# A fused metaformer block: raw weight loads on another queue, statistics in two halves, and the Silu's table

## The chip, the cores and the metric

The kernel runs on one core of a Trainium2 chip. The metric is the device time of one execution in microseconds. The core's engines are TensorE (PE; PEld is its weight load), VectorE (DVE), ScalarE (ACT), GpSimd (POOL) and SyncE (SP). SPq, ACTq and POOLq are the queues on which these issue DMAs.

## The reference

Two layers are applied to an image tensor of 16 x 256 x 16 x 16 (float32), which is 4096 tokens of 256 channels:

```python
x = x + L0_conv(ln_c(x))            # means, maxima, sigmoid gates, group norms
t = tokens(x)
t = t + L0_ffn(ln_t(t))             # mixture of 8 experts, top 2, hidden 512: silu(x w1) * (x w3), then w2
x = image(t)
x = x + weight @ ln_c(x) + bias     # L1_conv: a 1x1 convolution
t = tokens(x)
# L1_ffn: mixture of 8 experts, top 2, hidden 1024
router = softmax(ln_t(t) @ gate_w + gate_b);  scores, idx = top_k(router, 2)
for i in range(8):
    h = silu(xf @ w1[i] + b1[i])
    out += (h @ w2[i] + b2[i]) * comb[:, i:i + 1]
```

In the kernel the second mixture's w1, b1, w2, b2 are called v1, b1, v2, b2. "f = 0" is the first mixture, "f = 1" the second.

## The kernel before

Each engine has a program of its own, in an order written by hand, and the programs meet at semaphores. The order of the stages is: layer 0's convolution and the first routing (to about 302 us), the first experts (to about 600), the 1x1 convolution with its two normalizations and the second routing (to about 723), the second experts (to about 1115), and the tail that turns the tokens back into images.

**Experts.** Routing gives each expert a list of tokens, padded to tiles of 256, in all 35 tiles for each mixture here. `edges[e]` is the first tile of expert e, and every engine has a loop with run-time bounds per expert (`Fori(edges[e], edges[e + 1])`). GpSimd fetches the rows of a tile with an indirect DMA (`fetch`, L530), SyncE turns them with a DMA transpose (`turn_rows`, L419) into one of four buffers, TensorE multiplies up (`up`, L830) and down (`down0` L845 for f = 0, `down1` L857 for f = 1), and GpSimd adds the result rows into `rows_y` with an indirect DMA (`put`, L583). For f = 1 a tile goes so: ScalarE applies Silu to the four halves of the hidden layer (L1157), two activations each; VectorE splits each half into a high and a low float16 part (L1698, L1701); TensorE's down part needs the low part of each half; VectorE adds the bias b2 (L1713) once the put of the tile before has landed (`y_free`); ScalarE scales the rows by the routing weight (L1172), and GpSimd puts them. For f = 0, ScalarE's Silus are L1152, one for each quarter.

**Raw weights.** The second mixture's weights of an expert are 2 MB in float32. `load_raw(e)` issues four DMAs of 512 KB (L320, L323) into one of three buffers (`raw_v[e % 3]`); the buffers of experts 1 and 2 lie where the first mixture's w2 lies. ScalarE (L1109) and VectorE (L1594) split them into float16 parts in small pieces, one per tile, while the expert before is at work (`loop_highs`, `loop_lows`); VectorE does what is left at the expert's boundary (`rest_of`, L1621, L1626). `part_lo` counts the pieces. All loads are issued by SyncE: expert 0's at the start of the first experts' stage, those of 1 and 2 behind the tokens' return, expert 3's and then 4 to 7 between the transposes of the second stage.

**The stage between the experts.** SyncE loads the tokens back in eight DMAs (`load_tokens`, L395), with the load of the bias rows (L392) behind the fourth. VectorE takes statistics of all 32 token blocks (`result_stats`, L1391), then a chain of small operations with one square root on ScalarE (`deviations(2)`, L1216 to L1229, with `deviation(2)` at L942), then the results of eight image pairs (`result(i)`, L1402, L1408), with the statistics' chain of the second normalization for the first half of the pairs between results 3 and 4 (`deviations(3, .., 0)`). The convolution itself runs on TensorE (`mix_channels`, L912) on the tokens that it has turned (L903); ScalarE copies those from the banks (`result_columns`, L1016); the banks of a pair are free again when VectorE has added its result (`conv_added`). GpSimd adds the bias rows to the tokens (`add_bias`, L640). ScalarE normalizes the rows (`result_rows`, L1026, L1030) and VectorE makes their low parts (`result_lows`, L1415). Then comes the routing.

**Start of a stage of experts.** GpSimd makes three fetches of a tile each (`first_fetch`), then loads the gate's bias (f = 0, 2 KB) or b2 for all partitions (f = 1, `b2_all`, 1 MB, L574). The third fetch waits until VectorE has weighed tile 0 (`pick_weights`, L1666, L1669). ScalarE applies a Silu to a spare column (L1141) ahead of its loop.

## Time and profile before

| | |
|---|---|
| median of 3 runs | 1150.86 us (1150.52 to 1151.33) |
| the profiled execution, its own time | 1151.33 us |
| its span in the trace | 1149.6 us |
| PE busy | 878.1 us (76%) |
| DVE busy | 750.4 us (65%) |
| ACT busy | 575.9 us (50%) |
| POOL busy | 503.5 us (44%) |
| DMA | 152.24 MB, mean 132 GB/s |

The times in the trace are microseconds from the span's start. A timeline row has the start, the duration (from the first to the last of merged instructions), the engine, the line in the kernel, the operation, what it writes and reads, and in brackets the idle time of the engine just before it and what ended it. A wait that is put down to "issue" is for nothing that the profile shows. The shares of busy time are means over stages with different limits, so they don't say what a change in one stage is worth.

### The profile page before, as it was taken

The numbers are of one execution on the slowest core, as the hardware profiler recorded it, in microseconds if no ns is written. First come the engines' busy times: TensorE is split into PE (matmuls) and PEld (weight loads), VectorE is DVE, ScalarE is ACT, GpSimd is POOL, SyncE is SP. The second block draws the span as 40 slices with busy tenths as digits, with TensorE's granted clock in tenths as the row PEclk, the third lists the DMA queues.
The fourth block names the chain that finished last, engine by engine and source line by source line (L and its number), as shares of the span: only waits on it lengthen the run. The fifth ranks groups of instructions, "written<-read, shape, count | busy, mean of one in ns | idle before, by whom it ended". The sixth has DMA issues, their size and how long they took to land.

```text
span 1149.6 us, 25137 instructions
## 1 busy us (share of the span) xinstructions
PE 878.1 (76%) x7033; PEld 740.0 (64%) x7033; DVE 750.4 (65%) x1814; ACT 575.9 (50%) x1246; POOL 503.5 (44%) x412
## 2 busy tenths in 40 slices
PE   5321085874499999999964826599999999999975
PEld 4201064861288888888853712488888888888863
DVE  5899878999544444444446799466766767766540
ACT  4538266884245445444451466354564554655433
POOL 1198000000247667666661410354655655656640
PEclk8655599895599999999996965799999999999996
DMA  8248265784255565555659136656555464434438
GB/s 266 74 146 296 105 199 195 244 282 116 49 135 105 97 101 99 98 101 96 102 91 297 38 110 157 120 127 142 120 101 143 73 146 78 69 73 78 74 59 292
DMA packets 196629, 152.24 MB, mean 132 GB/s; under 512 B 97056, under 2 KB 181480, under 8 KB 196456
## 3 DMA queue, kind: packets, MB, share of 16 engines
q1 hardware_dynamic: 156536, 108.48, 33.1%
q0 software_dynamic: 27472, 38.97, 20.5%
q10 hardware_dynamic: 12576, 4.26, 1.4%
q8 instruction: 20, 0.33, 0.1%
q14 instruction: 25, 0.20, 0.1%
HBM read 92.35 MB, written 39.91 MB: 115 GB/s over the span
## 4 chain that ended last, share of the span: by engine, by line
PE 35%; DMA 25%; DVE 18%; issue 11%; SPq 4%; ACT 3%; DVEq 1%; POOL 1%; ACTq 1%; POOLq 0%
PE bank L857 14%; PE bank L830 12%; DMA columns<-region 8%; DMA region<-rows_x,region 8%; SPq L419 3%; DMA rows_y<-region 3%; PE bank L912 2%; DVE columns L1296 2%; DVE region L1275 2%; DMA tok<-rows_y 2%; DVE region L1273 2%; PE bank L734 2%; DMA wreg<-in_L_ffn_w_dram 1%; DVE wreg L261 1%; PE bank L812 1%
## 5 line engine op out<-in xcount | busy, mean ns | idle before, releaser
L830 PE MATMUL bank<-columns,wreg 128*128 x3360 | 382.8, 274 | 26.9 <-DMA columns<-region 26.8
L830 PEld LDWEIGHTS bank<-columns,wreg 128*128 128x128 f16 x3360 | 330.2, 98 | 68.9 <-issue 28.5
L583 POOL DMA_INDIRECT rows_y<-region x140 | 242.0, 1729 | 161.0 <-ACT region L1172 99.2
L530 POOL DMA_INDIRECT region<-rows_x,region x148 | 155.9, 1053 | 252.2 <-DVE region L1572 141.4
L857 PE MATMUL bank<-wreg,region 128*128 128x256 f16 x1680 | 189.2, 273 | 10.4 <-DVE region L1701 10.3
L857 PEld LDWEIGHTS bank<-wreg,region 128*128 128x128 f16 x1680 | 163.5, 98 | 32.1 <-DVE region L1701 13.4
L1157 ACT ACTIVATE region<-bank,b_t,wreg 128x256 f32<-128x256 f32 x280 | 137.3, 558 | 25.9 <-PE bank L830 25.5
L1706 DVE TENSOR_TENSOR region<-region 128x256 f16<-128x256 f32 x140 | 50.1, 420 | 107.2 <-ACT region L1164 107.2
L1172 ACT ACTIVATE region<-region 128x256 f32<-128x256 f32 x70 | 31.7, 500 | 163.4 <-DVE region L1713 163.4
L1701 DVE SCALAR_TENSOR_TENSOR region<-region,wreg 128x512 f16<-128x512 f32 x140 | 105.2, 751 | 5.0
L845 PE MATMUL bank<-wreg,region 128*128 (+1 forms) x864 | 100.2, 273 | 1.9 <-ACT region L1164 1.9
L1698 DVE TENSOR_SCALAR region<-region,wreg 128x512 f16<-128x512 f32 x140 | 70.5, 503 | 41.5 <-ACT region L1157 41.5
L1152 ACT ACTIVATE region<-bank,fac 128x256 f32<-128x256 f32 x140 | 62.7, 473 | 62.6 <-PE bank L830 61.8
L845 PEld LDWEIGHTS bank<-wreg,region 128*128 128x128 f16 x864 | 84.4, 98 | 12.0 <-ACT region L1164 2.2
L1134 ACT ACTIVATE region<-bank,region 128x256 f32 x72 | 30.2, 470 | 100.5 <-DMA rows_y<-region 83.8
L790 PE MATMUL bank<-columns 128*128 128x160 f16 x128 | 38.7, 313 | 32.6 <-DVE columns L1546 28.2
L1695 DVE SCALAR_TENSOR_TENSOR region<-bank,fac,region 128x256 f32<-128x256 f32 x140 | 58.9, 477 | 7.0 <-ACT region L1152 7.0
L1713 DVE SCALAR_TENSOR_TENSOR region<-bank,wreg,region 128x512 f32<-128x512 f32 x35 | 26.3, 751 | 55.9 <-PE bank L857 38.9
L578 POOL COPY region<-routed 128x4 uint32 x70 | 59.9, 855 | 4.8 <-DMA region<-rows_x,region 3.0
L968 ACT ACTIVATE wreg<-wreg 128x1024 f32<-128x1024 f32 x56 | 58.5, 1051 | 2.0 <-DMA wreg<-in_L_ffn_w_dram 1.6
L1594 DVE SCALAR_TENSOR_TENSOR wreg<-wreg (+1 forms) x68 | 47.7, 747 | 6.8 <-ACT wreg L1109 4.3
L790 PEld LDWEIGHTS bank<-columns 128*128 128x128 f16 x128 | 13.3, 104 | 58.5 <-DVE columns L1546 49.2
(285 smaller groups left out, 1156.0 us busy)
## 6 DMA issues: line engine op xcount, KB each, us to landing
wreg<-in_L_ffn_w_dram SPq DMA_DIRECT2D x112, 512.0 KB, 6.0
rows_x<-region SPq DMA_DIRECT2D x16, 512.0 KB, 6.5
rows_y<-tok SPq DMA_DIRECT2D x16, 512.0 KB, 6.8
tok<-rows_y SPq DMA_DIRECT2D x16, 512.0 KB, 6.8
wreg<-in_x_dram SPq DMA_DIRECT2D x4, 1024.0 KB, 9.4
out_dram<-columns ACTq DMA_DIRECT2D x16, 256.0 KB, 2.4
region<-rows_x,region POOLq DMA_INDIRECT x148, 2.9
columns<-region SPq DMA_TRANSPOSE x148
```

What stands on the lines that cost most here:

```text
L530: nc.gpsimd.indirect_dma_start(x_bits[:, b, r, 0:C + 2], None, rows_x[f], bass.IndirectOffsetOnAxis(ap=row_list, axis=0)).then_inc(xr_load ...
L578: nc.gpsimd.tensor_copy(now[:, b], moves[:, bass.ds(2 * t, 2), :]).then_inc(lists_copied[f], 1)
L583: nc.gpsimd.indirect_dma_start(rows_y[f], bass.IndirectOffsetOnAxis(ap=now[:, b, g_, 1:2], axis=0), (y_pair[:, b], y_rows)[f][:, g_, :], N ...
L830: last = pe.matmul(to, block, x_cols[:, bass.ds(b, 1), :, xs_, k, :].rearrange("p j r n -> p (j r) n"), start=(k == 0 and ws_ + xs_ == 0), ...
L845: last = pe.matmul(yb[:, r * C:(r + 1) * C], lhs[:, r * P:(r + 1) * P], w2_of(c, ws_), start=(c == 0 and r == 0 and hs + ws_ == 0), stop=( ...
L857: last = pe.matmul(yb[:, r * C:(r + 1) * C], lhs[:, c, r * P:(r + 1) * P], v_s[:, e % 2, c // 2, 1, ws_, (c % 2) * C:(c % 2 + 1) * C], sta ...
L968: act.activation(chunk_in[:, n % SLOTS], chunk_in[:, n % SLOTS], ACT.Square, accum_out=to).then_inc(summed, 1)
L1152: act.activation(gate_act[:, h, (c % 2) * TILE:(c % 2 + 1) * TILE], zb[c][:, 0:TILE], ACT.Silu, scale=fac[f][:, 0, e:e + 1]).then_inc(silu ...
L1157: last = act.activation(gate_act[:, h, c * TILE:(c + 1) * TILE], zb[h][:, c * TILE:(c + 1) * TILE], ACT.Silu, bias=b1_t[:, e, 2 * h + c:2 ...
L1695: dve.scalar_tensor_tensor(half(hid[:, h], c), zb[c][:, TILE:2 * TILE], fac[f][:, 1, e:e + 1], half(gate_act[:, h], c), ALU.mult, ALU.mult ...
L1698: dve.tensor_scalar(to_hi, gate_act[:, h], fac[f][:, 1, e:e + 1], None, ALU.mult).then_inc(hi_ready[f], 1)
L1701: dve.scalar_tensor_tensor(to_lo, gate_act[:, h], fac[f][:, 1, e:e + 1], to_hi, ALU.mult, ALU.subtract).then_inc(lo_ready[f], 1)
```

## The change

- ScalarE issues the raw weights in place of SyncE: expert 0's behind expert 0 of the first stage, those of 1, 2 and 3 in one go in the stage between the experts, behind the square root of `deviation(3, 0)`, and those of 4 to 7 in the second stage, ahead of the tiles of experts 1 to 4.
- The load of the bias rows is issued ahead of the tokens' return.
- The statistics of the returned tokens and the first normalization's chain are made in two halves, the second behind `deviations(3, .., 0)`; ScalarE's square root for the second half stands behind `result_rows(0)` and `result_rows(1)`.
- GpSimd's third fetch is issued behind the load of the gate's bias or of b2, and VectorE waits for these loads ahead of its first weights in both stages.
- The Silu on the spare column is gone.

```diff
-        spare_column = wreg[:, 32464:32465]
...
-                    if f == 0 and i == 4:
-                        sp.dma_start(bias_rows[:], ...).then_inc(bias_loaded, 16)
...
-                if f == 0:
-                    sp.wait_ge(w_lo, 6 * E)
-                    load_raw(sp, 0)
-                    turn_behind(0, 0, total + 2 - RING)
-                else:
-                    sp.wait_ge(v_lo, 4)
-                    load_raw(sp, 3)
-                    edges = [...]
-                    for e in range(4):
-                        turn_behind(1, edges[e], edges[e + 1])
-                        with sp.Fori(edges[e + 1], edges[e + 1] + 1) as n:
-                            sp.wait_ge(part_lo, n + 1)
-                        load_raw(sp, e + 4)
-                    turn_behind(1, edges[4], total + 2 - RING)
+                with sp.Fori(0, total + 2 - RING) as n:
+                    sp.wait_ge(z_ready[f], 4 * n + 4)
+                    turn_rows(f, n + RING)
...
+            sp.dma_start(bias_rows[:], ...).then_inc(bias_loaded, 16)
             load_tokens(0)
-            for e in (1, 2):
-                load_raw(sp, e)
...
                 first_fetch(1)
-                first_fetch(2)
...
                     pool.dma_start(b2_all, b2.partition_broadcast(P)).then_inc(y_free, 16)
+                first_fetch(2)
...
-                pool.wait_ge(stats, NT * 2 + 4 * i + 4)
+                pool.wait_ge(stats, NT * 2 + 4 * i + 4 + 16 * (i // 4))
...
-                    deviation(2)
+                    deviation(2, 0)
                     for i in range(2, 5):
                         result_columns(i)
                     deviation(3, 0)
+                    for e in (1, 2, 3):
+                        load_raw(act, e)
                     result_columns(5)
                     for i in range(2):
                         result_rows(i)
+                    deviation(2, 1)
...
+            def next_raw(e, first):
+
+                with act.Fori(first, first + 1) as n:
+                    act.wait_ge(part_lo, n + 1)
+                load_raw(act, e)
...
             def experts(f, edges):
                 act.wait_ge(fac_ready[f], 1)
-                act.activation(spare_column, fac[f][:, 0, 0:1], ACT.Silu)
...
                 for e in range(E):
+                    if f == 1 and 0 < e and e + 3 < E:
+                        next_raw(e + 3, edges[e])
                     with act.Fori(edges[e], edges[e + 1]) as n:
...
+                    if f == 0 and e == 0:
+                        load_raw(act, 0)
...
-            def result_stats():
+            def result_stats(half):
-                for i in range(HB):
+                for i in range(4 * half, 4 * half + 4):
...
-                dve.wait_ge(stats, NT * 3)
-                deviations(2, C, 1e-6)
+                dve.wait_ge(stats, NT * 2 + 16 + 32 * half)
+                deviations(2, C, 1e-6, half)
...
-                    result_stats()
+                    result_stats(0)
                     for i in range(4):
                         result(i)
                     deviations(3, C, 1e-5, 0)
+                    result_stats(1)
                     for i in range(4, HB):
                         result(i)
                         result_lows(i - 4)
...
             def experts(f, edges):      # VectorE
+                for loaded in (y_put, [y_free])[f]:
+                    dve.wait_ge(loaded, 16)
...
             experts(0, edges)
-            for b in range(2):
-                dve.wait_ge(y_put[b], 16)
             first_lows()
```

## Rows read from the trace of the kernel before

**Rows 1.** Windows: start:end us, busy (count) PE PEld DVE ACT POOL, PEclk, DMA, GB/s.
```profile
680.00:722.00 42.00, 19.97 (x66) 6.78 (x66) 38.82 (x160) 28.31 (x71) 0.00 (x0) 0.50 0.44 107
...
900.00:1110.00 210.00, 206.05 (x1884) 183.72 (x1882) 141.53 (x261) 112.64 (x229) 123.51 (x98) 1.00 0.47 84
```

**Rows 2.** Timeline, the tokens' return and the 1x1 convolution of layer 2.
```profile
607.36 0.98 SPq L392 DMA_DIRECT2D routed<-in_L_conv_bias_dram  x1
...
609.53 5.78 DVE L1391 BATCH_NORM_STATS2 st_lg<-tok 128x6 f32<-128x256 f32 x16 [5.85 <-DMA tok<-rows_y]
...
618.75 1.28 ACT L942 ACT_TABLE_LOAD   x1
...
626.44 0.48 DVE L1402 SCALAR_TENSOR_TENSOR tok<-bank,wreg,tok 128x256 f32<-128x256 f32 x1
...
648.43 0.22 ACT L942 ACTIVATE rstd<-var 128x16 f32<-128x16 f32 x1 [3.97 <-DVE var L1222]
...
650.51 0.48 DVE L1402 SCALAR_TENSOR_TENSOR tok<-bank,wreg,tok 128x256 f32<-128x256 f32 x1
...
650.62 2.08 ACT L1026 ACTIVATE wreg<-tok,mean,rstd 128x256 f32<-128x256 f32 x4 [1.00 <-DVE mean L1231]
...
655.62 1.13 ACT L1030 ACTIVATE region<-wreg 128x512 f16<-128x512 f32 x2
```

**Rows 3.** Timeline, SyncE's issues of raw weights (start, us, queue, line).
```profile
614.31 1.27 SPq L320 DMA_DIRECT2D wreg<-in_L_ffn_w_dram  x2
...
621.72 2.88 SPq L323 DMA_DIRECT2D wreg<-in_L_ffn_w_dram  x2
...
744.70 1.26 SPq L320 DMA_DIRECT2D wreg<-in_L_ffn_w_dram  x2
```

**Rows 4.** Timeline, the start of the second experts' stage.
```profile
728.46 0.16 DVE L1666 TENSOR_TENSOR region<-region 128x4 f32<-128x4 f32 x1 [5.61 <-issue]
...
732.67 0.63 POOL L574 DMA_DIRECT2D region<-in_L_ffn_b_dram  x1
...
735.09 0.49 DVE L1698 TENSOR_SCALAR region<-region,wreg 128x512 f16<-128x512 f32 x1 [2.97 <-ACT region L1157]
...
738.20 5.40 PE L857 MATMUL bank<-wreg,region 128*128 128x256 f16 x48
```

**Rows 5.** DMA issues by tile: KB each, median us from issue to landing.
```profile
region<-in_L_ffn_b_dram POOLq DMA_DIRECT2D x1, 1024.0 KB, 8.0
```

**Rows 6.** Timeline, tiles of the second experts' stage; the last is tile 34.
```profile
756.27 0.75 DVE L1713 SCALAR_TENSOR_TENSOR region<-bank,wreg,region 128x512 f32<-128x512 f32 x1 [3.27 <-DMA rows_y<-region]
...
760.39 5.42 PE L857 MATMUL bank<-wreg,region 128*128 128x256 f16 x48 [1.06 <-DVE region L1701]
...
765.94 0.75 DVE L1713 SCALAR_TENSOR_TENSOR region<-bank,wreg,region 128x512 f32<-128x512 f32 x1 [0.64 <-PE bank L857]
...
770.88 5.40 PE L857 MATMUL bank<-wreg,region 128*128 128x256 f16 x48
...
776.42 0.75 DVE L1713 SCALAR_TENSOR_TENSOR region<-bank,wreg,region 128x512 f32<-128x512 f32 x1 [1.23 <-PE bank L857]
...
783.54 5.41 PE L857 MATMUL bank<-wreg,region 128*128 128x256 f16 x48 [2.02 <-DVE region L1701]
...
1107.11 5.40 PE L857 MATMUL bank<-wreg,region 128*128 128x256 f16 x48
```

**Rows 7.** ScalarE by line: busy us, mean ns, idle before and its releaser.
```profile
L1152 ACT ACTIVATE region<-bank,fac 128x256 f32<-128x256 f32 x140 | 62.7, 473 | 62.6 <-PE bank L830 61.8 <-issue 0.8
...
L1157 ACT ACTIVATE region<-bank,b_t,wreg 128x256 f32<-128x256 f32 x280 | 137.3, 558 | 25.9 <-PE bank L830 25.5 <-issue 0.3
...
L1141 ACT ACT_TABLE_LOAD x2 | 2.6, 1283 | 9.4 <-issue 9.4
```

**Rows 8.** Timeline, the spare activation ahead of the second experts' stage.
```profile
721.24 1.28 ACT L1141 ACT_TABLE_LOAD   x1 [4.53 <-issue]
...
722.53 0.20 ACT L1141 ACTIVATE wreg<-wreg 128x1 f32<-128x1 f32 x1
```

More of the change, by code:

```diff
@@ L231, in bass_metaformer @@
         var_ready, sd_ready = sem("var_ready"), sem("sd_ready")
-        norm_order = {(0, 0): 1, (4, 0): 2, (1, 0): 3, (2, 0): 4, (3, 0): 5, (3, 1): 6}
+        norm_order = {(0, 0): 1, (4, 0): 2, (1, 0): 3, (2, 0): 4, (3, 0): 5, (2, 1): 6, (3, 1): 7}
         xn_ready, xn_turned, xt_ready, xt_used = sem2("xn_ready"), sem2("xn_turned"), sem2("xt_ready"), sem2("xt_used")
@@ L390, in load_tokens @@
                 for i in range(HB):
-                    if f == 0 and i == 4:
-                        sp.dma_start(bias_rows[:], bias.rearrange("c a -> (c a)").partition_broadcast(P)).then_inc(bias_loaded, 16)
                     if i >= 4:
@@ L419, in turn_rows @@
                     sp.dma_start_transpose(to, x_rows[:, bass.ds(n % 2, 1), r, 0:2 * C].rearrange("p j c -> p (j c)")).then_inc(xc_ready[r][f], 16)
-            def turn_behind(f, first, end):
-                with sp.Fori(first, end) as n:
-                    sp.wait_ge(z_ready[f], 4 * n + 4)
-                    turn_rows(f, n + RING)
             def turn_tiles(f):
@@ L455, in _ @@
                     sp.wait_ge(waited, each * m + more)
+            sp.dma_start(bias_rows[:], bias.rearrange("c a -> (c a)").partition_broadcast(P)).then_inc(bias_loaded, 16)
             load_tokens(0)
-            for e in (1, 2):
-                load_raw(sp, e)
             for waited, each, more in ((xc_ready[0][0], 16, 32), (xc_ready[1][0], 16, 32)):
@@ L939, in deviation @@
                 act.wait_ge(var_ready, norm_order[s, half])
-                at = slice(half * (NT // 2), (half + 1) * (NT // 2)) if s == 3 else slice(0, NT)
+                at = slice(half * (NT // 2), (half + 1) * (NT // 2)) if s in (2, 3) else slice(0, NT)
                 r, v = ((rstd1 if s == 2 else rstd[:])[:, at], var[:, at]) if s < 4 else (rstd_gn, var_gn)
@@ L1211, in deviations @@
             def deviations(s, count, eps, half=0):
-                at = slice(half * (NT // 2), (half + 1) * (NT // 2)) if s == 3 else slice(0, NT)
+                at = slice(half * (NT // 2), (half + 1) * (NT // 2)) if s in (2, 3) else slice(0, NT)
                 a, b = (st[:, at] if s < 4 else st_gn), [tmp[:, q, at] if s < 4 else tmp_gn[:, q, :] for q in range(4)]
```

5 lines of the change are left out of this document (2 added, 3 removed).

## The prediction

> **What bounds the kernel now.** I read the table of windows first, then the timeline of each stage that the change touches, the DMA issues, and ScalarE's groups by line. In the windows [rows 1] the reader is to see two kinds of stage. In the second experts' stage TensorE is busy 206 of 210 us at the full clock (1.00), so only what makes TensorE wait costs time. In the second routing VectorE is busy 38.8 of 42 us, TensorE's clock is 0.50, and what comes late out of the convolution ahead of it comes late at the experts too: I found no slack in VectorE's chain to the first fetch.
>
> A tile of the second experts is 48 matmuls up (L830) and 48 down (L857). Their beat shows in [rows 6]: VectorE's result line L1713 at 765.94, the next down part at 770.88, the next L1713 at 776.42, so 10.48 us for a tile and 5.54 from the start of a down part to L1713. From the first down part (738.20, [rows 4]) to that of tile 34 (1107.11, [rows 6]) lie 368.9 us; 34 beats of 10.48 are 356.3; the stalls between are 12.6 us. They are of two kinds: a put of the tile before that lands late (L1713 at 756.27 after 3.27 us on the DMA; five such, one behind each load of raw weights in this stage), and VectorE's rest of the weight split at an expert's boundary (783.54, where TensorE waited 2.02).
>
> **Part 1, the spare Silu goes.** It is the only Silu outside the loops over tiles. The build now shows one table load ahead of each experts' stage, on the spare's line, and none in a loop [rows 7], and the spare runs on it at once [rows 8]. Without it, a loop's head is reached with Exp's table on the first pass and with Silu's on the later ones, so unless the build lifts the load out, it must stand in the body: one of 1.28 us per tile, in front of the first Silu. I take that, as nothing else in the program guarantees the table there.
> In the first experts' stage it is hidden: ScalarE waits 62.6 us ahead of 140 Silus, four per tile, so 1.79 us per tile [rows 7], more than the load. In the second it waits 25.9/35 = 0.74 us per tile [rows 7], less than the load. From the late tile of [rows 6]: L1713 at 756.27 to the down part at 760.39 is 4.12 us, the chain L1713, scaling L1172, two Silus, L1698, L1701. An ordinary tile has 770.88 - 765.94 = 4.94, so 0.82 of slack. With the load the chain is 5.40 and the beat 5.40 + 5.54 = 10.94, 0.46 more. The load lies behind L1172, so it delays no put.
> The Trainium skill, page "ScalarE: Activation LUTs", section "What ACT_TABLE_LOAD costs", puts a drain of about 1.38 us on top of the 1.28. The rows show none: the load at 721.24 is followed by the activation at 722.53, 1.29 us later [rows 8], on an engine that had been idle, though. By the page the beat would be 12.32 us.
>
> **Part 2, raw weights issued by ScalarE.** In the first experts' stage one load of four DMAs (2.5 us at 0.63 each, 744.70 in [rows 3]) stands once behind expert 0, in the same slack as above, cost 0; with the slack gone it would be 2.5. In the second stage the loads for experts 4 to 7 stand ahead of experts 1 to 4, between L1172 and the first Silu; everything of ScalarE's next tile queues behind them, and through it L1698, L1701 and the down part. The condition they wait for (lows of the tile before) lies ahead of L1713 in VectorE's order, so it waits for nothing. At these four tiles the chain is 5.40 + 2.5 = 7.9 and the beat 13.5, 3.0 over 10.48. VectorE's rest of a split runs beside that. The put of that tile is slowed by the load as now, but falls due 13.5 us later, and the slowed put of [rows 6] let L1713 go after 3.27 us of waiting, so I take the put stalls as covered by this one. The load for expert 3 leaves the stage altogether.
> Sum for the stage: 28 ordinary beats x 0.46 = 12.9; four boundaries x 3.0 = 12.0; two more boundaries with a rest of a split, unchanged at 2.6 together (within the 2.18 that the beat 770.88 to 783.54 is over 10.48); 27.5 in place of 12.6: **+14.9**. Without the table load the chain at the four boundaries is 4.12 + 2.5 = 6.6 and the beat 12.2, 1.7 over, at the one of 783.54 the 2.2 that it has now: 7.3, with the 2.6 makes 9.9: **-2.7**.
>
> **Part 3, the statistics in two halves, and twelve issues between them.** Now 32 statistics, the chain, then results from 626.44 [rows 2]. After: the first 16 take 5.78 us from 609.53, moved by the bias DMA (0.98 to issue, now ahead of the tokens) to 610.5. VectorE alone would be ready at 610.5 + 5.78 + 2.1 (the square root of the half at 648.43 to the result at 650.51) = 618.4, 8.0 earlier. But the root stands in ScalarE behind the columns of image pair 1 and the table load, which ends at 620.03, or 621.0 with the bias: results from 623.1, **3.3 earlier**. The bias' own landing is earlier, so the adds on GpSimd lose nothing.
> Results 0 to 3 and the half of the second normalization keep their rhythm. Then result 4, now at 650.51, must wait for 16 statistics (5.78) and their chain, whose root (L942) stands in ScalarE behind 12 raw DMAs, the columns of pair 5 and the rows of pairs 0 and 1. In the time of before: ScalarE is free at 648.65; the DMAs; the columns 0.97 (to 649.62, where [rows 2] has it waiting 1.00); the rows 650.62 to 656.75 = 6.13; root and tail 2.1. The DMAs: 7.6 us at 0.63 each; or 15.5 at the 1.29 of SyncE's eight (614.31 to 624.60, [rows 3]) behind the eight token loads. I take eight cheap and four dear, 10.2, as SyncE's tenth and eleventh behind the tokens still took 0.63. That gives 648.65 + 10.2 + 0.97 + 6.13 + 2.1 = 668.1, less 3.3 is 664.8, against 650.51: **+14.3**. Bounds: 19.6 with the dear price; about 0 if nothing of ScalarE were in the way (650.51 + 5.78 + 2.1 - 8.0). Behind it on VectorE stand results 4 to 7, the lows and all of the routing; TensorE has one pair ahead and then waits.
>
> **Part 4, the b2 load ahead of the third fetch.** GpSimd issues it now at 732.67 [rows 4] and it lands 8.0 us later [rows 5]. After, it goes out right behind the second pair of fetches, when the first have landed and VectorE now takes its first weights, about 728.5; it lands at 736.5, and VectorE waits for it ahead of those weights. From 728.46 to the first L1698 at 735.09 are 6.63 us, 2.97 of them waiting, so 3.7 of work: L1698 at 740.2, the down part 1.3 later (L1698 and L1701) at 741.5 against 738.20: **+3.4**. Behind the wait stand the split for expert 1 and, through the weights, the third fetch, which has two tiles of time. Bounds: 0 if it lands in 4, 6 if it slows with the fetches. In the first stage the same wait is for 2 KB, and hidden by the transposes: 0.
>
> **Sum**, against the profiled execution's own 1151.33 us (span 1149.6): 14.3 + 3.4 + 14.9 = 32.6, 1183.9; the median of the runs lies 0.5 lower, so 1183.
>
> **Rivals.**
> - No load in the loops: the build lifts it out or finds the table safe. For it: that no loop holds one now. Against: now the table is made ready outside, which is the very thing removed. 1150.9 + 14.3 + 3.4 - 2.7 = 1166. Chance 0.19.
> - The load costs more than its row, since it now stands between activations (in the late tiles nothing idle is before it). At one more load's time, 1.3 us per load (my bound from [rows 8]), the 28 beats and four boundaries add 42: 1225. Chance 0.03, as [rows 8] speak against it. The Trainium skill's drain (same page and section) would do just this; at its 1.38 it would be 1228.
> - The split pays: ScalarE issues its DMAs in next to no time, the root of the first half is not late (8.0 earlier), and VectorE's second statistics fall into its waits between results. It decides at one point: result 4 must come less than 8.0 us behind the fourth result's place in the old rhythm. With no load in the loops the time is 1143. For it: VectorE now idles from result to result. Against: the 16 statistics stand in one block in its order, 5.78 us. Chance 0.08, a quarter of it within 0.2%.
>
> **How the numbers follow.** The forecast has 0.70; its own range is 1174 to 1192 (the issues at 7.6 or 15.5, b2 at 0 to 6). To hold 8 in 10 the range must reach the first rival: 1159 to 1194. Within 0.2% (2.3 us, about what a measurement tells from no change): 0.02; faster 0.06; slower 0.92.
>
> **What would show it.** ScalarE with some 70 table loads on the Silu lines; down parts 10.9 apart; four of about 13.5 with ScalarE's DMA issues ahead; result 4 some 14 us behind its place with VectorE waiting for L942; L1666 of the first tile some 8 us later behind the first fetch than now, waiting on b2. I am wrong if the loops hold no load, if ScalarE issues twelve DMAs in far less than 7 us, or if the root comes before the rows.

## The result

The changed kernel took 1178.66 us in the median of four runs (1178.17 to 1184.09), the kernel before 1151.09 (1150.52 to 1152.22). The ratio is 1.0249, with a 95% interval of 1.0218 to 1.0281, so the change costs 27.6 us in the medians. The forecast was 1183, its range 1159 to 1194.

The sum lands within 5 us, and that is luck: two of its steps missed by about 10 us and by 12.5 us, in opposite directions (the first experts' stage with its start, and the second experts' stage), and the two misses cancel. The profiled execution of the changed kernel took 1181.54 us (span 1179.8), 2.9 over its median, and lies 30.2 over the profiled execution of before. I cut both spans at the same events; each column is the time from the event above it.

| stage, up to | before | after | difference | forecast |
|---|---|---|---|---|
| end of the first routing | 300.5 | 303.1 | +2.6 | 0 |
| first up part of the first experts | 8.9 | 10.5 | +1.5 | 0 |
| issue of the bias rows or of the tokens' return, whichever is first | 295.8 | 304.2 | **+8.4** | 0 |
| result 4 | 45.2 | 58.6 | +13.4 | +14.3 |
| end of the second routing | 72.2 | 72.1 | -0.1 | 0 |
| first down part of the second experts | 15.5 | 17.6 | +2.0 | +3.4 |
| down part of tile 34 | 368.9 | 371.3 | **+2.4** | +14.9 |
| end | 42.5 | 42.5 | 0.0 | 0 |
| sum | 1149.6 | 1179.8 | +30.2 | +32.6 |

Nothing is edited ahead of the first row. Its 2.6 us are of the size of the 2.9 by which this execution lies over its median, and in the fourteen profiles of this case the row ranges from 298.4 to 303.1.

### The profile page after: what moved, and what is told of

It is laid out like the page before. It is cut to its first block, busy times and chain, and to the rows that moved or that the text cites. A ratio compares the mean times of both kernels' runs of the same rounds, so it can differ in the third digit from the quotient of the medians.

```text
span 1179.8 us, 25135 instructions
## 1 busy us (share of the span) xinstructions
PE 883.0 (75%) x7033; PEld 743.8 (63%) x7033; DVE 752.3 (64%) x1826; ACT 583.7 (49%) x1251; POOL 504.1 (43%) x412
## 3 DMA queue, kind: packets, MB, share of 16 engines
q1 hardware_dynamic: 143736, 91.70, 27.6%
## 4 chain that ended last, share of the span: by engine, by line
PE 38%; DMA 22%; DVE 18%; issue 10%; SPq 4%; ACT 4%; ACTq 2%; POOL 1%; DVEq 1%; POOLq 0%
PE bank L836 15%; PE bank L809 13%; DMA columns<-region 8%; DMA region<-rows_x,region 7%; SPq L416 3%; PE bank L891 2%; DVE columns L1287 2%; DVE region L1266 2%; PE bank L713 2%; DVE region L1264 1%; DMA rows_y<-region 1%; DVE wreg L1632 1%; PE bank L791 1%; DVE wreg L260 1%; DMA out_dram<-columns 1%
## 5 line engine op out<-in xcount | busy, mean ns | idle before, releaser
L809 PE MATMUL bank<-columns,wreg 128*128 x3360 | 384.9, 275 | 37.0 <-DMA columns<-region 22.7
L809 PEld LDWEIGHTS bank<-columns,wreg 128*128 128x128 f16 x3360 | 331.3, 99 | 80.1 <-issue 38.5
L1161 ACT ACTIVATE region<-region 128x256 f32<-128x256 f32 x70 | 31.8, 500 | 154.1 <-DVE region L1707 154.1
L1122 ACT ACTIVATE region<-bank,region 128x256 f32 x72 | 30.2, 471 | 100.3 <-DMA rows_y<-region 81.0
L891 PE MATMUL bank<-conv_wt,columns 128*128 128x272 f32 x128 | 37.2, 442 | 24.9 <-DVE wreg L1394 24.9
```

Of the source, the lines that this page charges most:

```text
L809: last = pe.matmul(to, block, x_cols[:, bass.ds(b, 1), :, xs_, k, :].rearrange("p j r n -> p (j r) n"), start=(k == 0 and ws_ + xs_ == 0), ...
L891: last = pe.matmul(zb[2 * j + h][:, 0:C + 2 * E], xt[:, j, k, h * P:(h + 1) * P], conv1_wt[:, k], start=(k == 0), stop=(k == KC - 1))
```

## The profile after

The windows that answer to [rows 1] (the first is 26 us later; the second starts 30 us later and is 10 us shorter; columns as there):

```profile
706.00:748.00 42.00, 19.94 (x66) 6.82 (x66) 38.53 (x161) 28.32 (x71) 0.00 (x0) 0.50 0.46 107
930.00:1130.00 200.00, 195.47 (x1787) 174.24 (x1785) 135.69 (x250) 107.49 (x218) 117.64 (x93) 1.00 0.47 84
```

The second routing and the later part of the second experts are as they were: VectorE busy 38.5 of 42, TensorE 98% busy at a granted clock of 1.00. The time was lost elsewhere.

**The first experts' stage, forecast 0.** The timeline shows TensorE's up parts (L809), and ScalarE's issues of raw load 0 behind expert 0:

```profile
347.84 5.40 PE L809 MATMUL bank<-columns,wreg 128*128 x48
...
349.38 0.69 ACTq L319 DMA_DIRECT2D wreg<-in_L_ffn_w_dram  x1
...
350.76 1.36 ACTq L322 DMA_DIRECT2D wreg<-in_L_ffn_w_dram  x2
...
364.47 1.89 PE L809 MATMUL bank<-columns,wreg 128*128 x8 [8.61 <-DMA columns<-region]
```

The chain of waits of the same kernel (start, us, what):

```profile
344.22 2.86 DMA columns<-region
348.84 3.29 DMA region<-rows_x,region
352.33 11.75 DMA columns<-region
364.47 6.73 PE bank L809 x48
```

ScalarE's own 2.7 us of issuing delays nobody, as the prediction said. The two megabytes do. SyncE's transpose of the tile fetched beside them takes 11.75 us instead of 2.9, and TensorE stands for 8.61 us. Before, SyncE issued this load itself at 322.68, behind the transposes that fill all four buffers (SyncE's issue in the kernel before, and GpSimd's next fetch):

```profile
322.68 1.28 SPq L320 DMA_DIRECT2D wreg<-in_L_ffn_w_dram  x2
...
335.38 1.03 POOL L530 DMA_INDIRECT region<-rows_x,region  x1 [1.17 <-issue]
```

GpSimd fetches no rows from 319.5 to 335.4 there, so no transpose is due, and the load meets neither a fetch nor a transpose. In the changed kernel it starts in the steady state, where the chain of waits goes from a fetch (2.8) to a transpose (2.9) to the next fetch in every tile of 7.86 us.

**The start of the first experts, forecast 0.** TensorE's first up part, before and in the changed kernel:

```profile
309.43 8.08 PE L830 MATMUL bank<-columns,wreg 128*128 x48 [12.21 <-DMA columns<-region]
```

```profile
313.54 3.81 PE L809 MATMUL bank<-columns,wreg 128*128 x17 [13.74 <-DVEq L1668]
```

Before, it waited for the transposed tile. Now it waits for `dve.sem_inc(hid_ready, LAG)` (L1668), a count which VectorE raises ahead of its loop, and which the change put behind the wait for the gate's bias.

**Between the experts.** The rows that answer to [rows 2] and [rows 3]: the first half's root behind its table load, result 0, the first and the last of the six rows with the twelve issues, and what stands behind them. SyncE issues the bias at 617.74, ahead of the tokens.

```profile
633.44 1.28 ACT L921 ACT_TABLE_LOAD   x1
634.74 0.22 ACT L921 ACTIVATE wreg<-var 128x16 f32<-128x16 f32 x1
...
636.11 0.48 DVE L1393 SCALAR_TENSOR_TENSOR tok<-bank,wreg,tok 128x256 f32<-128x256 f32 x1
...
656.12 1.25 ACTq L319 DMA_DIRECT2D wreg<-in_L_ffn_w_dram  x2
...
665.34 2.57 ACTq L322 DMA_DIRECT2D wreg<-in_L_ffn_w_dram  x2
668.02 1.09 ACT L995 ACTIVATE columns<-bank 128x512 f32<-128x512 f32 x2 [11.69 <-issue]
668.99 2.07 ACT L1005 ACTIVATE wreg<-tok,mean,rstd 128x256 f32<-128x256 f32 x4
...
675.00 0.21 ACT L921 ACTIVATE wreg<-var 128x16 f32<-128x16 f32 x1
675.24 0.25 DVE L1215 RECIPROCAL st_lg<-wreg 128x16 f32<-128x16 f32 x1 [9.93 <-ACT wreg L921]
676.36 0.48 DVE L1393 SCALAR_TENSOR_TENSOR tok<-bank,wreg,tok 128x256 f32<-128x256 f32 x1
```

Result 0 comes 18.4 us behind the first issue, before 21.2: 2.8 earlier, with the root right behind the table load. The twelve issues take 11.8 us (656.12 to 667.91), the first four 0.6 each and the last four 1.3. The root (L921) runs at 675.00, and VectorE waits 9.93 us for it.

**The second experts.** First the start (answers to [rows 4] and [rows 5]: GpSimd's b2 load and VectorE's wait for it), then down parts from the first one on, with ScalarE's issues between them (answers to [rows 6]).

```profile
754.39 0.62 POOL L552 DMA_DIRECT2D region<-in_L_ffn_b_dram  x1
760.59 0.16 DVE L1658 TENSOR_TENSOR region<-region 128x4 f32<-128x4 f32 x1 [11.97 <-DMA region<-in_L_ffn_b_dram]
```

```profile
766.00 5.40 PE L836 MATMUL bank<-wreg,region 128*128 128x256 f16 x48
777.11 5.45 PE L836 MATMUL bank<-wreg,region 128*128 128x256 f16 x48 [0.46 <-DVE region L1695]
...
799.35 5.41 PE L836 MATMUL bank<-wreg,region 128*128 128x256 f16 x48 [0.45 <-DVE region L1695]
...
806.41 1.28 ACTq L319 DMA_DIRECT2D wreg<-in_L_ffn_w_dram  x2
...
809.89 3.76 ACT L1146 ACTIVATE region<-bank,b_t,wreg 128x256 f32<-128x256 f32 x8 [3.14 <-PE bank L809]
...
812.27 5.41 PE L836 MATMUL bank<-wreg,region 128*128 128x256 f16 x48 [1.80 <-DVE region L1695]
822.76 5.40 PE L836 MATMUL bank<-wreg,region 128*128 128x256 f16 x48
```

The beats are 11.1 us three times (766.00 to 799.35), 12.9 at the issues, then 10.5: only expert 0's tiles have the longer beat. ScalarE's groups by line say why (answers to [rows 7]), and a tile of expert 0 shows the table load in place (answers to [rows 8]):

```profile
L1141 ACT ACT_TABLE_LOAD x4 | 5.1, 1283 | 7.3 <-DVE wreg L1573 7.3
L1146 ACT ACT_TABLE_LOAD x4 | 5.1, 1283 | 4.8 <-issue 4.7
```

```profile
783.64 0.91 ACT L1161 ACTIVATE region<-region 128x256 f32<-128x256 f32 x2 [3.95 <-DVE region L1707]
...
784.57 1.28 ACT L1146 ACT_TABLE_LOAD   x1
785.86 2.39 ACT L1146 ACTIVATE region<-bank,b_t,wreg 128x256 f32<-128x256 f32 x5
```

Eight table loads stand on the Silu lines, four for each mixture, not the 70 of the forecast.

## The experiments

Each of the twelve kernels was timed beside the kernel before on the same chip, whose median there was 1149.7 to 1151.1 us. The microseconds behind a ratio are its distance from 1 times that median; they differ from the difference of the two medians by up to 1.7 us. By the same reckoning the changed kernel costs 28.7 us. Before a stage's time in one profile is read, its spread has to be known between kernels in which the stage's code is that of before. The first experts take 293.7 to 297.7 us from their first up part to the first issue behind them (six kernels). The second experts take 367.0 to 368.9 from the first to the last down part (six), but 372.7 in a kernel in which only their start is edited, by puts that land late. A difference of such a size is no evidence by itself; a named wait in the timeline is.

**1. The spare Silu alone**

```diff
-        spare_column = wreg[:, 32464:32465]
...
-                act.activation(spare_column, fac[f][:, 0, 0:1], ACT.Silu)
```

> The kernel before with the spare Silu taken out and nothing else. The prediction's part 1 (a load per tile in every loop) expects 34 beats of the second stage to grow by 0.46 us where no boundary hides it: about +13 us, 1164. The reading of the changed kernel's trace (loads only in the loops of expert 0, four tiles in each mixture) expects 8 loads on the Silu lines, three or four beats of 11.1 in place of 10.48, some of it into a stall that is there anyway: +1 to +2.5 us, 1152 to 1153.5.

Measured: 1154.49 us, ratio 1.0030 (1.0012 to 1.0047), 3.4 us. ScalarE's groups show the same eight table loads, here those of the second stage, whose beats in expert 0 are 11.1:

```profile
L1155 ACT ACT_TABLE_LOAD x4 | 5.1, 1283 | 4.7 <-issue 4.7
```

(The row for the first stage's Silu is alike, with its own four.) So the load does go into the loops, but into expert 0's alone, whose four tiles are 4 of 35. The second stage takes 374.2 in this profile; of its 5.3 over before, the beats explain 1.9, and most of the rest lies in beats lengthened by late puts. The 3.4 us are above the 1 to 2.5 expected from the trace, with an interval that holds these, and far below the prediction's 13. The later loops are entered with Silu's table set from the loop before. That the build works from this is my reading; where the loads stand is shown.

**2. Raw load 0 on ScalarE alone**

```diff
                 if f == 0:
-                    sp.wait_ge(w_lo, 6 * E)
-                    load_raw(sp, 0)
                     turn_behind(0, 0, total + 2 - RING)
...
+                    if f == 0 and e == 0:
+                        load_raw(act, 0)
```

> The kernel before with expert 0's raw weights issued by ScalarE behind expert 0 of the first stage, nothing else. The prediction costed it at nothing. The reading of the changed kernel's trace (the transposes of tile 5 take 11.75 us beside the load, with no tile in hand) expects +8 to +9 us, about 1159.5, one stall of some 8 us of TensorE on columns<-region at tile 5.

Measured: 1158.48 us, ratio 1.0088 (1.0059 to 1.0118), 10.1 us. The first experts take 305.4, 9.6 more than before, with the same stall, behind a transpose of 11.98 us in the chain of waits:

```profile
358.69 3.57 PE L828 MATMUL bank<-columns,wreg 128*128 x19 [8.61 <-DMA columns<-region]
```

The loss of the first stage is this one edit.

**3. Raw load 0 late, but on SyncE**

```diff
                     sp.wait_ge(w_lo, 6 * E)
+                    first_edge = sp.value_load(bounds[0:1, 1:2], min_val=0, max_val=TILES)
+                    turn_behind(0, 0, first_edge)
                     load_raw(sp, 0)
-                    turn_behind(0, 0, total + 2 - RING)
+                    turn_behind(0, first_edge, total + 2 - RING)
```

> The kernel before with the same load at about the same moment (behind the transposes that follow expert 0's tiles), but issued by SyncE as before. If the moment is what costs (the load's bytes beside a chain of fetch and transpose that has no slack), it costs about as much as from ScalarE: +6 to +9 us. If the other queue is what costs (the transposes no longer in one line with the load), it costs under 1.5 us.

Measured: 1154.42 us, ratio 1.0034 (1.0016 to 1.0052), 3.9 us. The stage takes 300.1, 4.3 more. On SyncE's queue the load stands ahead of the next transpose, and it is the fetch beside it that takes long, 7.93 us in place of 2.8 (the chain of waits), after which TensorE stands for 4.21:

```profile
365.03 7.93 DMA region<-rows_x,region
```

```profile
377.58 2.74 PE L832 MATMUL bank<-columns,wreg 128*128 x12 [4.21 <-DMA columns<-region]
```

Neither expectation was met (6 to 9 us, or under 1.5). Read as it stands, the place costs about half, and the place together with the other queue all of it. But the issue came some two tiles later here than ScalarE's (363.24, in run 2 343.60), so the two parts aren't separated cleanly.

**4. Raw load 0 in four parts**

```diff
                 if f == 0:
-                    sp.wait_ge(w_lo, 6 * E)
-                    load_raw(sp, 0)
...
                 for e in range(E):
+                    if f == 0 and 1 <= e <= 4:
+                        raw, q = raw_v[0], e - 1
+                        if q < KC:
+                            act.dma_start(raw[:, 2 * q:2 * q + 2, 0], v1[0, ...]).then_inc(raw_loaded[0], 16)
+                        else:
+                            act.dma_start(raw[:, :, 1, ...], v2[0]...).then_inc(raw_loaded[0], 16)
```

> The kernel before, with raw load 0 of the first experts' stage issued by ScalarE as in the changed kernel, but one DMA of 512 KB ahead of each of experts 1 to 4, not four in one go. Theory A (two megabytes asked for in one go crowd out one DMA transpose, which took 11.75 us beside them in place of 2.9): each quarter delays its neighbours by a quarter at most, and the sum of the stage's stalls is under 3 us where the load in one go cost 9.6 in this stage; the time is 0 to 3 us above before. Theory B (any weight DMA of ScalarE's queue beside the transposes stalls the one next to it until it has landed, whatever its size): four stalls of about 2 us each, the stage again 8 to 10 us longer, the time 1158 to 1160. Theory C (the place matters alone, TensorE has no slack once the stage is under way): as A for the sizes, but no stall at all only if the quarters fall into gaps of the transposes; 2 to 6 us. A and C part at 3 us.

Measured: 1156.47 us, ratio 1.0036 (1.0014 to 1.0058), 4.1 us. The first experts take 298.1, 2.3 more than before and at the edge of the spread. One wait of TensorE, 2.42 us, is new. It stands behind the second part, issued at 385.29, and comes from a slow fetch (timeline, and the chain of waits):

```profile
394.19 2.10 PE L828 MATMUL bank<-columns,wreg 128*128 x9 [2.42 <-DMA columns<-region]
```

```profile
384.76 5.37 DMA region<-rows_x,region
```

Theory B, a stall for any load on ScalarE's queue, is out. Behind the first part TensorE does not wait, and behind the third and fourth for 0.44 and 0.70 us, as it does for 0.7 to 1.2 at three places of the kernel before. Theory A (the bytes asked for in one go) and theory C (the place alone, 2 to 6 us) part at 3 us, and this run doesn't separate them: whether the four together cost 2 or 4 us it does not say, since another 2.4 of this execution's time lies at the start of the second experts, where nothing is changed.

**5. The b2 load ahead of the third fetch alone**

```diff
                 first_fetch(1)
-                first_fetch(2)
...
+                first_fetch(2)
...
             def experts(f, edges):
+                for loaded in (y_put, [y_free])[f]:
+                    dve.wait_ge(loaded, 16)
```

> The kernel before with the gate's bias and b2 loaded ahead of the third fetch and waited for ahead of VectorE's first weights, nothing else. The prediction's part 4: +3.4 us, 1154.3, all of it at the first down part of the second stage. The changed kernel's trace has b2 land 6.0 us after its issue in place of 8.0, so first down part 17.1 us after the first fetch in place of 15.05: +2.0 there, and up to +1.5 at the start of the first stage, where the wait for the gate's bias and the first transposes stand later: +2 to +3.5 in all. The rival that the wait is hidden: under 0.5.

Measured: 1155.01 us, ratio 1.0046 (1.0028 to 1.0064), 5.3 us. In the timeline VectorE waits for the gate's bias in the first stage, 2 KB, and for b2 in the second:

```profile
309.38 0.16 DVE L1666 TENSOR_TENSOR region<-region 128x4 f32<-128x4 f32 x1 [8.46 <-DMA gate_b<-in_L_ffn_gate_b_dram]
...
732.22 0.16 DVE L1666 TENSOR_TENSOR region<-region 128x4 f32<-128x4 f32 x1 [11.98 <-DMA region<-in_L_ffn_b_dram]
```

The first up part comes 10.5 us behind the first routing, before 8.9, and the first down part of the second stage 17.9 us behind the second routing, before 15.5. That is 1.6 and 2.4, 4.0 of the 5.3. All four kernels with this edit show 10.5 at the first place, and all others 8.7 to 9.0. At the second place the four show 16.7 to 17.9, and the others 15.0 to 16.8 but for one of 17.9, so there the wait is plain and its cost less certain. In the first stage the up part waits for L1676, this kernel's `hid_ready` count, for 13.77 us, as in the changed kernel.

**6. The split alone**

```diff
-                    result_stats()
+                    result_stats(0)
                     for i in range(4):
                         result(i)
                     deviations(3, C, 1e-5, 0)
+                    result_stats(1)
...
-                    deviation(2)
+                    deviation(2, 0)
...
                         result_rows(i)
+                    deviation(2, 1)
```

> The kernel before, with the statistics of the returned tokens and the first normalization's chain in two halves alone; raw loads stay on SyncE. The prediction's sum without its 10.2 us of DMA issues: result 4 comes 14.3 - 10.2 = 4.1 us later than before against the tokens' return (45.25 us behind it before, about 49.3 here), and the time is 3 to 5.5 us above before. The rival that the split pays: result 0 some 3 us earlier and result 4 not later than now, the time 0 to 8 us below before.

Measured: 1157.14 us, ratio 1.0050 (1.0028 to 1.0072), 5.8 us. Result 0 is 4.6 us earlier (16.6 behind the tokens' issue for 21.2), result 4 is 2.3 later (47.5 for 45.2). Between them stand the block of statistics and its chain:

```profile
643.67 5.32 DVE L1392 BATCH_NORM_STATS2 st_lg<-tok 128x6 f32<-128x256 f32 x16
...
652.83 0.48 DVE L1403 SCALAR_TENSOR_TENSOR tok<-bank,wreg,tok 128x256 f32<-128x256 f32 x1
```

The rival that the split pays falls: it costs. The 2.3 us are less than the 4.1 expected. The profiled execution is the fastest of the seven (1151.89 us), and it shows only these 2.3 of the 5.8 us; the rest I can't place.

**7. The raw loads of experts 1 to 3 on ScalarE alone**

```diff
-                    sp.wait_ge(v_lo, 4)
-                    load_raw(sp, 3)
...
             load_tokens(0)
-            for e in (1, 2):
-                load_raw(sp, e)
...
                     deviation(3, 0)
+                    for e in (1, 2, 3):
+                        load_raw(act, e)
```

> The kernel before, with the raw loads of experts 1, 2 and 3 issued by ScalarE in one go behind the square root of the second normalization's first half, and the statistics whole. Theory A (what stands behind the twelve issues in ScalarE's queue pays for them, whatever it is): the rows of pairs 0 and 1 come some 11.8 us later, VectorE's low parts of pair 0, which stand behind result 4, wait for them, about 10 us, and all of the routing behind; result 4 itself is not late; the time is 8 to 11 us above before. Theory B (only the square root of the second half is sensitive, and without a root behind the issues they are hidden): no more than 2 us above before.

Measured: 1161.3 us, ratio 1.0095 (1.0071 to 1.0119), 10.9 us. Result 4 is not late (44.9). The rows behind the issues are, and VectorE's low parts (L1413) wait for them:

```profile
645.99 1.35 ACTq L320 DMA_DIRECT2D wreg<-in_L_ffn_w_dram  x2
...
658.72 1.09 ACT L1012 ACTIVATE columns<-bank 128x512 f32<-128x512 f32 x2 [12.52 <-issue]
```

```profile
662.30 1.29 DVE L1413 SCALAR_TENSOR_TENSOR region<-wreg,region 128x512 f16<-128x512 f32 x2 [10.96 <-ACT region L1026]
```

From result 4 to the end of the routing it is now 83.1 us, before 72.2: 10.9 more, the whole loss. Theory A holds.

**8. The changed kernel with the second root ahead of the issues**

```diff
                     deviation(3, 0)
+                    deviation(2, 1)
                     for e in (1, 2, 3):
                         load_raw(act, e)
                     result_columns(5)
                     for i in range(2):
                         result_rows(i)
-                    deviation(2, 1)
```

> The changed kernel, with the square root of the second half ahead of the twelve DMA issues instead of behind the rows of pairs 0 and 1. The prediction's step (result 4 waits for the root behind issues, columns and rows): VectorE's 9.9 us of waiting for L921 goes; if nothing else waits the time falls by 8 to 10 us against the changed kernel, to about 1169. The rival (the wait moves on to the rows and their low parts, which still stand behind the issues): result 4 about 10 us earlier, but the first low parts as late as now, and the time within 2 us of the changed kernel, 1177 to 1180.

Measured: 1184.1 us, ratio to the kernel before 1.0290 (1.0265 to 1.0316), where the changed kernel has 1.0249 (1.0218 to 1.0281). The root is on time, and the wait moves:

```profile
667.18 0.25 DVE L1215 RECIPROCAL st_lg<-wreg 128x16 f32<-128x16 f32 x1 [0.28 <-ACT wreg L921]
...
682.78 1.29 DVE L1406 SCALAR_TENSOR_TENSOR region<-wreg,region 128x512 f16<-128x512 f32 x2 [11.18 <-ACT region L1009]
```

Result 4 comes 48.4 us behind the first issue instead of 58.6, and the end of the routing 83.1 behind result 4 instead of 72.1: 10.3 gained, 11.0 given back. The rival of this run holds in its mechanism; the time came out 4 us over its range of 1177 to 1180, 2.5 of it in the first experts' stage (306.7 for 304.2), which has the same code in both.

**9. The raw loads of experts 4 to 7 on ScalarE alone**

```diff
-                    for e in range(4):
-                        turn_behind(1, edges[e], edges[e + 1])
-                        with sp.Fori(edges[e + 1], edges[e + 1] + 1) as n:
-                            sp.wait_ge(part_lo, n + 1)
-                        load_raw(sp, e + 4)
-                    turn_behind(1, edges[4], total + 2 - RING)
+                    turn_behind(1, 0, total + 2 - RING)
...
+                    if f == 1 and 0 < e and e + 3 < E:
+                        next_raw(e + 3, edges[e])
```

> The kernel before, with the raw loads of experts 4 to 7 issued by ScalarE ahead of the tiles of experts 1 to 4, as in the changed kernel; the loops hold no table load, since the Silu on the spare column stays. The prediction's own sum without a table load: each boundary's beat 10.48 + 1.7 = 12.2 us, the put stalls behind the loads covered by it, 9.9 of stalls in the stage for 12.6 before: from the first to the last down part 366 us, 2.7 less than the 368.9 before, the time within 3 us below before. The rival (the issues wait for nothing less than before, but the put of the tile still lands late on top of them): beats of 13.5 and more at the four boundaries, the stage 3 to 6 us longer and the time up by as much. What the changed kernel's own trace lets one expect: 12.3 at a boundary, the stage within 2 us of before.

Measured: 1150.67 us, ratio 1.0000 (0.9974 to 1.0026). The stage takes 368.91, what it took before; with a spread of 1.9 us in this stage and an interval of 3 us, that means no cost above some 2 to 3 us. At the boundary to expert 1 the beat is 12.68, before 12.66: VectorE's rest of the split hides the issues. At the others it is 12.26, 12.31 and 12.08, near the 12.2 of the sum. But the put of such a tile lands late nevertheless and makes the next beat 11.86 (down parts of the boundary to expert 2 and of the tile behind it, and VectorE's result line, L1715 in this kernel):

```profile
814.15 5.41 PE L851 MATMUL bank<-wreg,region 128*128 128x256 f16 x48 [1.62 <-DVE region L1703]
826.01 4.21 PE L851 MATMUL bank<-wreg,region 128*128 128x256 f16 x37 [1.21 <-DVE region L1703]
```

```profile
821.89 0.75 DVE L1715 SCALAR_TENSOR_TENSOR region<-bank,wreg,region 128x512 f32<-128x512 f32 x1 [2.82 <-DMA rows_y<-region]
```

**10. The changed kernel with the spare Silu**

```diff
+        spare_column = wreg[:, 32464:32465]
...
+                act.activation(spare_column, fac[f][:, 0, 0:1], ACT.Silu)
```

> The changed kernel with the Silu on the spare column put back. The prediction's term of 0.46 us for each of 28 beats: 12.9 us less than the changed kernel, about 1166. What the trace of the changed kernel shows (table loads in the four tiles of expert 0's loops alone, beats of 11.1 there): 4 x 0.62 = 2.5 us less in the second stage, nothing in the first, about 1176; no table load on the Silu lines of either loop.

Measured: 1177.87 us, ratio to the kernel before 1.0238 (1.0193 to 1.0283). No table load is on a Silu line of a loop, the beats of expert 0 are 10.5, and the stage takes 369.15, 2.2 less than in the changed kernel. That is 0.2 over before, where the prediction's sum for exactly these edits, without table loads, had -2.7. In the medians the two differ by 0.8 us, less than the intervals can tell. The prediction's 12.9 are excluded.

**11. The second half's statistics between the results**

```diff
             def result(i):
                 for j in range(2):
                     ...
                     last.then_inc(conv_added[j], 1)
+                    if i < 4 and j == 0:
+                        stats_of(4 + i)
...
                     deviations(3, C, 1e-5, 0)
+                    deviations(2, C, 1e-6, 1)
...
                     deviation(3, 0)
+                    deviation(2, 1)
```

> The kernel before, with the statistics in two halves, but the second half's sixteen not in one block: four of them between the two pairs of each of results 0 to 3, where VectorE waited 1.23 us for TensorE's banks in the run with the split alone, and the chain of the second half with its square root directly behind that of the second normalization's first half. Theory (the split lost by its block: 5.3 us of statistics and 3.1 of chain in front of result 4 against 4.6 gained at result 0): result 0 at 16.6 behind the tokens' return as there, results 0 to 3 some 4.6 to 4.7 us apart, result 4 at 41 to 42 in place of 45.25, and the time 2 to 4 us below before. The rival (TensorE's rhythm sets the results, since it turns, mixes and waits for banks that VectorE now frees later): the four statistics push the banks' release and with it every pair, result 4 at 45 or later, the time the same or above before.

Measured: 1149.39 us, ratio 0.9995 (0.9968 to 1.0022). Result 0 comes at 16.7. The four statistics lie between the two pairs:

```profile
617.52 0.48 DVE L1400 SCALAR_TENSOR_TENSOR tok<-bank,wreg,tok 128x256 f32<-128x256 f32 x1
...
618.47 1.39 DVE L1391 BATCH_NORM_STATS2 st_lg<-tok 128x6 f32<-128x256 f32 x4
619.78 0.46 DVE L1400 SCALAR_TENSOR_TENSOR tok<-bank,wreg,tok 128x256 f32<-128x256 f32 x1
...
644.02 0.48 DVE L1400 SCALAR_TENSOR_TENSOR tok<-bank,wreg,tok 128x256 f32<-128x256 f32 x1
```

Result 4 comes at 43.2, for 45.2 before, 47.5 with the split alone and 58.6 in the changed kernel. The theory's mechanism is there, at half its size: the second half's chain and root stand in front of result 4 as a whole (3.6 us from root to root), and the two chains together take 7.5 us, of which my 41 to 42 counted about 6. In the time 2 us are not to be told from no change with these runs.

**12. The same, with expert 3's raw load issued by SyncE behind those of 1 and 2**

```diff
                 else:
-                    sp.wait_ge(v_lo, 4)
-                    load_raw(sp, 3)
...
             for e in (1, 2):
                 load_raw(sp, e)
+            sp.wait_ge(v_lo, 4)
+            load_raw(sp, 3)
```

> As the run with the statistics between the results, and expert 3's raw load issued by SyncE behind those of 1 and 2, ahead of the second experts' stage. The late put behind that load in the second stage (VectorE's 3.27 us of waiting and a beat longer by 1.2 us before) goes; the stage 1.2 us shorter; in all 3 to 5 us below before. The rival: the load's two megabytes beside the weights of 1 and 2 and the routing's DMAs delay something in the routing, and the gain is given back: the same as the run without it.

Measured: 1148.34 us, ratio 0.9977 (0.9950 to 1.0004). Result 4 comes at 43.9. It has the lowest median of all kernels tried, but its interval still holds no change, so no version is shown to beat the kernel before. The second stage is not shorter by the 1.2 us expected: it takes 369.7, before 368.9. The late put behind load 3, at 756.27 in [rows 6], is absent here, but it lengthens no beat either in five kernels that issue this load as before (runs 2, 3, 4, 9 and 11; in 9 and 11 VectorE waits for it for 1.86 and 1.34 us without effect). It costs time in some executions and not in others, so the edit can't be credited with its absence.

## Why the prediction was right, and which of its steps were not

- **Part 1, the table load: place half right, sum wrong.** The load goes into the loops, as argued, but only into those of expert 0. The step that failed is "it must stand in the body: one of 1.28 us per tile", taken for all 35. Its reason, the first pass enters with Exp's table, applies to the first loop alone. The beat of such a tile was near, 11.12 for the forecast 10.94. In place of the 12.9 us of 28 beats stand 1.9 (three beats), or 2.2 by run 10.
- **The rival that the load costs more than its row is out.** In a tile of expert 0 the load starts at 784.57, right behind L1161, and the Silus at 785.86, 1.29 later. The Trainium skill, page "ScalarE: Activation LUTs", section "What ACT_TABLE_LOAD costs", would have a drain of 1.38 us on top. With this busy engine, too, the trace does not agree: 1.29 us is the load's row and nothing more.
- **Part 2, the first stage: wrong, 0 forecast, 8.4 measured, 9.6 in the run with this edit alone.** The step that failed is "cost 0": it weighed only ScalarE's issuing time against ScalarE's slack. The bytes were left out. The edit moved two megabytes from a gap in the fetches to the middle of a chain of fetch and transpose without slack. The chain of waits of the kernel before lists exactly these two DMAs there. The Trainium skill, page "DMA: Bandwidth & Descriptors", section "Issuing engines are not separate DMA queues", says that DMAs started by ScalarE, SyncE or GpSimd run on the same 16 DMA engines and interleave. The transpose of 11.75 us beside the load fits that.
- **Part 2, the second stage: the boundaries were over-sized, and the puts behind them were left out.** The forecast was a beat of 13.5 at four boundaries, or 12.2 without a table load. None of them holds one, and the changed kernel shows 12.9, 12.3, 12.3 and 12.1; of the first, 12.7 were there before. The other half of the forecast, "I take the put stalls as covered by this one", failed: behind three of the four the put stalls the tile that follows (its beat is 11.72, 10.97 and 11.75, so 1.24, 0.49 and 1.27 over 10.48). So of the 12.5 us by which the stage was too dear, 11.0 are table loads in ordinary beats, 4.3 the boundaries and 0.3 the two others, less 3.0 for these puts. By runs 9 and 10 the issues cost nothing that can be told from zero, where the sum without table loads had -2.7.
- **Part 3: right in size, and half in mechanism.** +14.3 was forecast and +13.4 measured at result 4; 2.8 earlier for the 3.3 at result 0; 11.8 us of issues for the 10.2; 9.9 us of waiting for the root. Smaller terms missed and cancelled: results 0 to 3 ran faster (20.0 us from result 0 to the second normalization's root, before 22.0), and from the root to result 4 went 1.4 us for the 2.1. But the root is only the first thing that waits. With it out of the way the low parts of pair 0 wait 11.2 us, and with no second root at all they wait 11.0. The cost sits in ScalarE's order: twelve issues ahead of the columns and rows which all the rest needs.
- **Part 4: the wait is there, its size off.** L1658 goes at 760.59 behind an 11.97 us wait, 6.2 us after the issue of b2 and not 8.0. The down part is 2.0 later for the forecast 3.4. The 2 KB of the first stage were forecast as "hidden by the transposes: 0" and cost 1.5. VectorE waits 8.4 us for them, where before it waited 6.6 for the fetch. The transposes don't hide that, because TensorE's first up part waits for VectorE's `hid_ready` count behind this wait. The forecast looked at the weights alone.
- **The sum** was 32.6 for 30.2 mainly because the second stage was 12.5 too dear and the first stage with its start 9.9 too cheap; the middle was 0.9 and the start of the second stage 1.4 too dear, the routing 0.1, and 2.6 are the execution's own. The range's own lower end doesn't follow from its terms either: 1183 less 2.6 (issues at 7.6) less 3.4 (b2 at 0) is 1177, not 1174. The rival without a load in the loops (1166) missed the second stage by 5.1 us (-2.7 for +2.4) and the first stage as the forecast did.
- **Single edits do not add up exactly.** The runs with one edit each give 3.4 + 10.1 + 5.3 + 5.8 + 10.9 + 0 = 35.5 us for the 28.7 of the whole, each with 2 to 3 us of uncertainty. What the two halves of the middle stage cost together (16.7 alone, 13.4 in the trace of both) is part of that. The earlier issue of the bias rows was not run alone. With it result 0 comes 16.8 to 18.4 us behind the first issue (the changed kernel, runs 8 and 10), with the split alone 16.6, so it may cost up to 1.8 us; no run shows that it does.

## What to carry to other kernels

When a load moves to another queue, charge it three times: the issuing time to everything behind it on the new engine, the bytes to every DMA that is under way at its new place, and only then its own landing. Look in the chain of waits for the DMAs of the stage; in this kernel, where fetch and transpose follow one another without a gap, two megabytes in one go were hidden only where the buffers had just been filled, and in four parts they cost 2 to 4 us in place of 10. When a wait moves, look at every count that the waiting engine raises behind it. And where an engine is blocked by a row of issues, moving one consumer ahead of it (run 8) only moved the wait to the next one: look for another place for the row itself.

## What the runs showed of the hardware

- A DMA transpose of 2.9 us took 11.75 and 11.98 us when two megabytes of weights were asked for on another engine's queue beside it. Issued on SyncE's own queue, some two tiles later, the load stretched the fetch beside it to 7.93 us from 2.8. Beside a single DMA of 512 KB a fetch took 5.37 us; behind the three other such DMAs of that run TensorE waited 0.70 us at most.
- ScalarE's issues of 512 KB start at 0.6 us each and rise in a row of twelve: to 1.3 in the mean of a pair in the changed kernel (11.8 us in all), and up to 1.75 in run 7 (3.50 us for a pair, 12.6 in all).
- A table load between two activations on a busy ScalarE cost 1.29 us from its start to the next activation, no more than its row of 1.28.
